# Attention buffers in three copies, loop bodies of three items, values projected one item ahead

## The diff under test

The loop bodies hold three items and the loops make 18 turns in place of nine. All buffers of attention have three copies: those of two get a third, and the loaded context and the turned input, six copies in one buffer before, are in three each (a load of context goes out four items ahead in place of six). The distance and mask buffers move into a tensor that is free in those stages. The values are projected one item ahead, into the `back` bank, in the middle of the body; the turned output moves into the `front` bank, at the end of the body. With that the waits change: VectorE waits for the values' projection ahead of the division, in place of ScalarE's copy of the turned output; ScalarE waits for the last projection into `front`, copies the turned output after both exponentials in place of between them; TensorE waits for `vpad_ready` of its own item ahead of the values' product in place of the item before at the end of the body. Matmuls, exponentials and vector operations are as many and as large as before.

```diff
-        kv6 = sb("kv6", [P, 6, P])
-        xcT = sb("xcT", [P, 2, P])
+        kv3 = sb("kv3", [P, 3, P])
+        xcT = sb("xcT", [P, 3, P])
...
-        ex = sb("ex", [P, 2, NH * P])
+        ex = sb("ex", [P, 3, NH * P])
...
-        T_ps, q_ps, v_ps = front[:, 0:P], front[:, P:2 * P], front[:, 3 * P:4 * P]
+        T_ps, q_ps, oT_ps = front[:, 0:P], front[:, P:2 * P], front[:, 3 * P:4 * P]
         pv_ps, mT_ps = back[:, 0:2 * P], back[:, 2 * P:2 * P + 64].bitcast(BF16)
-        oT_ps, o_ps, tr_ps = back[:, 0:P], back[:, P:2 * P], back[:, 2 * P:4 * P]
+        o_ps, v_ps, tr_ps = back[:, 0:P], back[:, P:2 * P], back[:, 2 * P:4 * P]
...
         def no(I):
-            return 6 * I[0] + I[1]
+            return 3 * I[0] + I[1]
...
-            turns = 9
+            turns = 18
             for n in range(start, first):
                 peeled(n)
             with eng.Fori(0, turns) as t:
-                for k in range(first, first + 6):
+                for k in range(first, first + 3):
                     body((t, k), lambda k: True)
-            for n in range(first + 6 * turns, stop):
+            for n in range(first + 3 * turns, stop):
                 peeled(n)
...
# the queue that loads
-                    if s < 4 and has(6):
-                        sp.wait_ge(S["vproj_ready"], nth("vproj_ready", s, no(I)))
+                    if s < 4 and has(4):
+                        sp.wait_ge(S["vproj_ready"], nth("vproj_ready", s, no(by(I, 1))))
                         sp.sem_inc(S["sp_step"], 1)
-                        load_ctx(by(I, 6))
+                        load_ctx(by(I, 4))
...
# TensorE, body
                     if has(-3):
                         pe.wait_ge(S["o_ready"], nth("o_ready", s, no(by(I, -3))))
-                    if s != 3 and has(-4):
-                        pe.wait_ge(S["oT_ready"], nth("oT_ready", s, no(by(I, -4))))
                     if s != 3 and has(-5):
                         pe.wait_ge(S["x_done"], nth("x_done", s, no(by(I, -5))))
+                    if has(0):
+                        pe.wait_ge(S["vpad_ready"], nth("vpad_ready", s, no(I)))
                     pe.sem_inc(S["pe_step"], 1)
                     if has(-2):
                         values(by(I, -2))
...
                     if has(-2):
                         by_row(by(I, -2))
-                    if s != 3 and has(-3):
-                        pe.transpose(oT_ps, o_sb[:, slot(by(I, -3), 2), :], ident).then_inc(S["oT_out"], 1)
                     if s != 3 and has(-4):
-                        pe.matmul(o_ps, oT[:, slot(by(I, -4), 2), :], wm[:, 3, :], start=True, stop=True
+                        pe.wait_ge(S["oT_ready"], nth("oT_ready", s, no(by(I, -4))))
+                        pe.matmul(o_ps, oT[:, slot(by(I, -4), 3), :], wm[:, 3, :], start=True, stop=True
                                   ).then_inc(S["wo_ready"], 1)
+                    if has(1):
+                        project_v(by(I, 1))
...
-                    if has(-1):
-                        pe.wait_ge(S["vpad_ready"], nth("vpad_ready", s, no(by(I, -1))))
                     pe.sem_inc(S["pe_step"], 1)
+                    if s != 3 and has(-3):
+                        pe.wait_ge(S["o_ready"], nth("o_ready", s, no(by(I, -3))))
+                        pe.transpose(oT_ps, o_sb[:, slot(by(I, -3), 3), :], ident).then_inc(S["oT_out"], 1)
                     if has(4):
                         turn(by(I, 4))
                     if has(3):
                         project(by(I, 3))
-                    if has(0):
-                        project_v(I)
...
# ScalarE, body
                     if has(0):
                         exps(I, 0)
+                        exps(I, 1)
+                    front_written(I, has)
                     if s != 3 and has(-3):
-                        copy_out(by(I, -3), lambda k: has(-3 + k))
-                    if has(0):
-                        exps(I, 1)
+                        copy_out(by(I, -3))
...
# VectorE
-                    if s != 3 and has(-3):
-                        dve.wait_ge(S["oT_ready"], nth("oT_ready", s, no(by(I, -3))))
-                    if s != 3 and has(-4):
+                    if has(1):
+                        dve.wait_ge(S["vproj_ready"], nth("vproj_ready", s, no(by(I, 1))))
+                    elif s != 3 and has(-4):
                         dve.wait_ge(S["wo_ready"], nth("wo_ready", s, no(by(I, -4))))
...
-                        keys(by(I, 2), lambda k: has(2 + k))
-                    if has(-1):
-                        values_in(by(I, -1))
+                        keys(by(I, 2))
...
                     if has(-2):
                         divide(done)
+                    if has(1):
+                        values_in(by(I, 1))
```

More of the change, by code:

```diff
@@ L119, in build @@
         qs = qk[:, 3, 0:3 * P].rearrange("p (a n) -> p a n", a=3)
[L121 to L124, removed]
-        ex = sb("ex", [P, 2, NH * P])
-        ffb = sb("ffb", [P, 2, NH * P], BF16)
[L128 to L132, removed]
+        vpad = sb("vpad", [P, 3, HG, P])
+        negmax = sb("negmax", [P, 3, NH])
+        mparts = sb("mparts", [P, 3, P], BF16)
+        mT = sb("mT", [P, 3, P], BF16)
+        ex = sb("ex", [P, 3, NH * P])
+        ffb = sb("ffb", [P, 2, NH * P], BF16)
+        rec = sb("rec", [P, 3, NH])
+        pv_sb = sb("pv_sb", [P, 3, 2 * P])
+        o_sb = sb("o_sb", [P, 3, P])
+        oT = sb("oT", [P, 3, P])
+        y_sb = sb("y_sb", [P, 3, P])
         work = qk[:, :, :]
@@ L136, in build @@
         qT = ffb[:, 1, :].rearrange("p (a n) -> p a n", a=4)
[L137 to L141, removed]
         xqT = sb("xqT", [P, 4, P + 2])
@@ L150, in build @@
         logs = xT_all[:, :, 0:NC]
+        h_flat = h_all[:, :, :].rearrange("p a n -> p (a n)")
+        bias_a, bias_b = 20 * P, 20 * P + 18 * NC
+        dist4 = h_flat[:, bias_a:bias_b].bitcast(BF16).rearrange("p (b c n) -> p b c n", b=3, c=4)
+        mask4_raw = h_flat[:, bias_a:bias_a + 12 * NC].bitcast(I32).rearrange("p (b c n) -> p b c n", b=3, c=4)
+        mask4_u8 = h_flat[:, bias_a:bias_a + 3 * NC].bitcast(U8).rearrange("p (b c n) -> p b c n", b=3, c=4)
+        mask4 = h_flat[:, bias_a + 12 * NC:bias_b].bitcast(BF16).rearrange("p (b c n) -> p b c n", b=3, c=4)
+        biasf = h_flat[:, bias_b:bias_b + 3 * NC].rearrange("p (b n) -> p b n", b=3)
+        bparts = h_flat[:, bias_b + 3 * NC:bias_b + 3 * NC + 9 * NC // 2].bitcast(BF16).rearrange(
+            "p (b m n) -> p b m n", b=3, m=3)
         wconv = h_all[:, 0:12, :].rearrange("p a n -> p (a n)").rearrange("p (k n) -> p k n", k=3)
@@ L190, in build @@
         z = nc.dram_tensor("z", [NZ, P], F32, kind="Internal").ap()
-        names = """consts_in weights_in stage_w_in u_out ctx_in0 ctx_in1 ctx_in2 ctx_in3 ctx_in4 ctx_in5 bias_in0 bias_in1 pe_step b_out0 b_out1 b4_in0 b4_in1 b4_in2 b4_read u_in0 u_in1 u_in2
-            y_out0 y_out1 y_in0 y_in1 y_in2 y_in3 moe_w_in out_done stage_go sq_in sq_out dve_step setup_dve setup_pe
+        names = """consts_in weights_in stage_w_in u_out ctx_in0 ctx_in1 ctx_in2 bias_in0 bias_in1 bias_in2 pe_step b_out0 b_out1 b_out2 b4_in0 b4_in1 b4_in2 b4_read u_in0 u_in1 u_in2
+            y_out0 y_out1 y_out2 y_in0 y_in1 y_in2 y_in3 moe_w_in out_done stage_go sq_in sq_out dve_step setup_dve setup_pe
             xn_ready T_ready xcT_ready proj_ready vproj_ready vpad_ready q_ready k_ready bln_ready
@@ L204, in build @@
         USES.update({n: [0, 1, 2, 3] for n in ("xn_ready", "xbo_ready")})
-        USES.update({f"ctx_in{b}": [0, 1, 2, 3] for b in range(6)})
+        USES.update({f"ctx_in{b}": [0, 1, 2, 3] for b in range(3)})
         USES.update({n: [0, 1, 3] for n in ("bias_ready",)})
-        USES.update({n: [1, 3] for n in ("bias_in0", "bias_in1")})
-        USES.update({n: [0] for n in ("bln_ready", "biasf_ready", "bleft_ready", "bias2_ready", "bias3_ready", "b_out0", "b_out1", "b4_in0", "b4_in1", "b4_in2", "b4_read")})
+        USES.update({n: [1, 3] for n in ("bias_in0", "bias_in1", "bias_in2")})
+        USES.update({n: [0] for n in ("bln_ready", "biasf_ready", "bleft_ready", "bias2_ready", "bias3_ready", "b_out0", "b_out1", "b_out2", "b4_in0", "b4_in1", "b4_in2", "b4_read")})
         USES.update({n: [3] for n in ("eps_ready",)})
         USES.update({n: [0, 1, 2, 4] for n in ("oT_out", "oT_ready", "wo_ready")})
-        USES.update({n: [4] for n in ("u_in0", "u_in1", "u_in2", "y_out0", "y_out1")})
+        USES.update({n: [4] for n in ("u_in0", "u_in1", "u_in2", "y_out0", "y_out1", "y_out2")})
         USES.update({n: [10, 11, 12, 13] for n in ("f_T", "f_xT")})
@@ L229, in slot, with nth_dma @@
             return I[1] % m
[L231 to L235, removed]
+        def nth_dma(name, s, I, per=1):
+            b = slot(I, 3)
+            before = USES[f"{name}{b}"].index(s) * len(range(b, NB, 3))
+            return 16 * per * (before + I[0] + I[1] // 3 + 1)
         def bc(ap, n):
@@ L359, in load_ctx @@
```

(115 more changed lines are left out.)

7 lines of the change are left out of this document (2 added, 5 removed).

## The computation

```
x = x + L0_xattn(layernorm(x), ctx, ctx, distances)   # stage 0: bias -log(distance) on the scores
x = x + L0_ffn(layernorm(x))
x = x + L1_xattn(layernorm(x), ctx, ctx, mask)        # stage 1: mask
x = x + L1_ffn(layernorm(x))
x = x + L2_xattn(layernorm(x), ctx)                   # stage 2: causal
x = x + L2_ffn(layernorm(x))
x = x + L3_xattn(layernorm(x), ctx, ctx, mask)        # stage 3: mask, no output projection
x = x + L3_ffn(layernorm(x))                          # stage 4: causal self-attention; then top-2 of 8 experts
# in each attention, for every head:
q = x @ Wq.T + bq; k = ctx @ Wk.T + bk; v = ctx @ Wv.T + bv
out = softmax(q k^T / sqrt(8) + bias) @ v;  y = concat(out) @ Wo.T + bo
```

## Baseline

| | before |
|---|---|
| time, median of 3 (lowest to highest) | 3188.92 us (3175.95 to 3193.15) |
| time of the profiled execution, and its span | 3186.81 us, 3185.0 us |
| busy: TensorE matmul, weight load | 2477.9 us (78%), 1825.2 us (57%) |
| busy: VectorE, ScalarE, GpSimd | 2058.8 (65%), 1525.3 (48%), 737.2 us (23%) |
| matmuls, as many weight loads | 46829 |
| exponentials of attention (L975), two an item, five stages | 640 |
| mean of one exponential, of one reduction to the maxima (L1338) | 1031 ns, 1166 ns |

### Its profile

One profiled execution on the slowest core, in us unless ns is written; L12 is line 12 of the kernel. 1 busy time (PEld: TensorE's weight loads), 2 busy tenths in 40 slices (PEclk: granted clock), 3 DMA queues, 4 the chain that ended last, 5 costly groups with the idle time before them and its releaser, 6 DMA issues.

```text
span 3185.0 us, 120706 instructions
## 1 busy us (share of the span) xinstructions
PE 2477.9 (78%) x46829; PEld 1825.2 (57%) x46829; DVE 2058.8 (65%) x5678; ACT 1525.3 (48%) x3530; POOL 737.2 (23%) x999
## 2 busy tenths in 40 slices
PE   2888886599997997899989599972988863239993
PEld 1766665377774443677754377751766652227773
DVE  5666666878885776788842499976766656602223
ACT  4555455366663343566654266656544443213331
POOL 1333320044440000000000233320000004755552
PEclk9999997599999999999989699995999995569997
DMA  8333333122231000000000011122000011112215
GB/s 224 86 78 82 78 81 141 26 57 61 58 98 63 0 0 10 12 12 12 12 1 1 18 27 25 26 67 66 24 23 22 22 52 51 46 51 74 60 42 171
DMA packets 247960, 163.59 MB, mean 51 GB/s; under 512 B 135892, under 2 KB 221818, under 8 KB 246662
## 3 DMA queue, kind: packets, MB, share of 16 engines
q1 hardware_dynamic: 238470, 145.67, 17.2%
q0 software_dynamic: 9216, 13.88, 1.3%
HBM read 107.89 MB, written 56.82 MB: 52 GB/s over the span
## 4 chain that ended last, share of the span: by engine, by line
PE 60%; ACT 11%; issue 11%; DVE 9%; POOL 4%; SPq 2%; DMA 2%; ACTq 1%; DVEq 0%; POOLq 0%
PE ps L586 10%; PE ps L607 9%; ACT ex L975 8%; PE ps L760 6%; PE ps L579 5%; PE ps L892 4%; PE ps L882 4%; POOL slots L1871 4%; DVE negmax L1338 3%; PE ps L592 3%; PE ps L616 2%; PE ps L547 2%; PE ps L829 2%; PE ps L838 2%; PE ps L551 2%
## 5 line engine op out<-in xcount | busy, mean ns | idle before, releaser
L975 ACT ACTIVATE ex<-ps 120x1024 f32<-120x1024 f32 (+1 forms) x640 | 651.7, 1031 | 464.3 <-PE ps L592 464.3
L1338 DVE TENSOR_REDUCE negmax<-ps 128x8 f32<-128x960 f32 (+1 forms) x640 | 746.3, 1166 | 142.9 <-PE ps L551 137.8
L607 PE MATMUL ps<-ex,vpad 120*32 120x128 f32 (+1 forms) x10240 | 356.4, 280 | 57.7 <-ACT ex L975 33.0
L586 PE MATMUL ps<-qk 32*120 32x128 f32 (+1 forms) x10240 | 380.7, 281 | 21.7 <-issue 21.5
L607 PEld LDWEIGHTS ps<-ex,vpad 120*32 120x32 f32 (+1 forms) x10240 | 275.0, 111 | 141.5 <-issue 140.5
L1822 POOL TENSOR_SCALAR ffb<-ffb 128x480 bf16<-128x480 int32 (+1 forms) x128 | 232.4, 1816 | 497.1 <-PE ps L592 371.1
L586 PEld LDWEIGHTS ps<-qk 32*120 32x120 f32 (+1 forms) x10240 | 329.6, 186 | 27.4 <-issue 26.9
L1871 POOL DMA_INDIRECT slots<-xw,slot_of x128 | 132.0, 1031 | 587.4 <-DVEq L1718 546.0
L1377 DVE RECIPROCAL rec<-ps 128x16 f32<-128x16 f32 x256 | 66.0, 258 | 304.7 <-ACT oT L967 304.5
L1322 DVE SCALAR_TENSOR_TENSOR qk<-ps,cols,cpack 128x480 f32<-128x480 f32 (+1 forms) x320 | 228.9, 715 | 38.7 <-ACT qk L956 38.7
L1159 ACT ACTIVATE ex<-ps 128x512 f32<-128x512 f32 x160 | 95.5, 597 | 278.9 <-PE ps L882 278.9
(11 more groups left out here) (245 smaller groups left out, 4910.9 us busy)
## 6 DMA issues: line engine op xcount, KB each, us to landing
dist<-b_dram SPq DMA_DIRECT2D x256, 90.0 KB, 2.2
kv<-in_ctxT SPq DMA_DIRECT2D x256, 60.0 KB, 1.8
ffb<-in_mask SPq DMA_DIRECT2D x256, 60.0 KB, 1.9
slots<-xw SPq DMA_DIRECT2D x1, 10560.0 KB, 30.9
h_all<-slots SPq DMA_DIRECT2D x40, 264.0 KB, 2.7
z<-xw SPq DMA_DIRECT2D x1, 8192.0 KB, 25.6
b_dram<-bparts SPq DMA_DIRECT2D x64, 90.0 KB, 2.0
w_sb<-in_L_W SPq DMA_DIRECT2D x2, 2048.0 KB, 10.2
```

Of the source, the lines that this page charges most:

```text
L586: pe.matmul(bank(I, g)[:, k * P:(k + 1) * P], kblk[of, slot(I, 3), k * nk:(k + 1) * nk], qs[of, slot(I, 3), :], start=False, stop=False, s ...
L607: mm = pe.matmul(pv_ps[of, b * P:(b + 1) * P], vpad[0:nk, j, 2 * k + b, of], ex[0:nk, j, h * P:(h + 1) * P], start=b == 0 and k == 0, stop ...
L975: act.activation(ex[0:nk, slot(I, 2), c * 1024:(c + 1) * 1024], pair_of(I, c)[0:nk].rearrange("p a n -> p (a n)"), ACT.Exp).then_inc(S["e_ ...
L1338: dve.tensor_reduce(negmax[:, slot(I, 2), 2 * HG * c:2 * HG * c + 2 * HG].rearrange("p (b a) -> p b a", b=2), pair_of(I, c)[:, :, 0:HG * n ...
```

## A guess before measuring

TensorE was taken to set attention's pace, with its loop fetched anew in stages 0 and 4. 3189 - 50 (stage 4) - 35 (stage 0) - 10 (waits) + 10 (turns) = 3104 us; predicted 3105 us, range 3050 to 3160 us.

## On the chip

Faster: a run takes 4.6% less time than it did.

The changed kernel took 3042.44 us (median of four, 3041.58 to 3043.61), the kernel before 3191.03 us beside it (3175.95 to 3194.57): a ratio of 0.954, with a 95% interval of 0.951 to 0.957. That is faster by 149 us; the forecast was 3105 us, with a range of 3050 to 3160 us.

The account below looks back on a forecast made before the run.

Parts of the forecast that it names:

- The fetch as the reason: TensorE's six-item attention loop is fetched anew each turn in stages 0 and 4; three-item bodies bring fetches to stage 2's level.
- Stage 4, 50 us: Attention stage 4: items go from 5.9 to 5.05 us; 64 items would save 56 us, of which 50 is taken.
- Stage 0, 35 us: Attention stage 0: an item takes 6.7 us; with more matmuls and a bias exchange, 0.55 us an item is saved, 35 us.
- The waits, 10 us: Waits moved off VectorE and ScalarE free little, as TensorE's order stays as long: 10 us saved over all stages.
- Nine more turns a stage, 10 us: Nine more loop turns in each of five stages cost some tenths of a microsecond each, about 10 us added.
- The way to the other side: Each turn is fetched however short its body: 18 more turns at 6.1 us, about 3299 us; chance of slower 0.07.

## Review

### Why the prediction was too high

**Main cause.** The gain is mostly TensorE's loop, which is no longer fetched anew while it turns. With the bodies set back to six items and all else of the change kept, the kernel took 3147 us in place of 3042: 105 us, 66 of them in stage 0 and 41 in stage 4, none in the other three stages, and the packets of the instruction queue rose from 95 to the 219 of the kernel before. Where such a body starts over, TensorE stood about 3 us with nothing in the profile to hold it. The second part is VectorE's wait for ScalarE ahead of the division: a wait of that kind put back cost 42 us with short bodies and 36 us with bodies of six. Both undone together gave 3183 us, where the kernel before took 3194. Eleven microseconds, by the one trace of each in stage 4, are left without a shown cause.

**The fetch as the reason, right.** The prediction read from the instruction queue that a six-item body is fetched in each turn of stages 0 and 4 (88 and 50 packets) and not in stage 2 (13), and that a body of three would not be. The changed kernel moved 12, 13 and 11 packets in stages 0, 4 and 2. Bodies of nine made stages 1, 2 and 3 stall too (74 to 79 packets each, 22 to 59 us), though nothing else of them changed: it is the length of the body, not the stage's own transfers. The reading "in each of its turns" was wrong for stage 4: its long stalls lie twelve items apart, at every second start of a turn.

**Stage 4, 50 us, nearly right.** The stage became 58 us shorter. The way was to take the spacing of an undisturbed item (5.05 us) against the mean of a window (5.9 us). It came near in part by luck: both figures were low. Over the whole stage the items lay 6.08 us apart (382.8 us over 63), and the undisturbed ones between two stalls 5.15 on the mean; these give 59 us. And all 50 us were put down to the loop, which gave 41; 17 us stayed gained with bodies of six, and belong to the rest of the change.

**Stage 0, 35 us, half of what it was.** This is the step that failed most. The prediction guessed 0.55 us an item there, because stage 0 has more matmuls and an exchange of the bias, in place of reading the undisturbed spacing as it did in stage 4. Stage 0 became 71 us shorter, 66 by the loop. The trace of the kernel before had the size; these are two values' products in its chain of waits in stage 0, away from a start of the loop:

```profile
365.38 1.08 PE ps L607 x32
...
370.90 1.08 PE ps L607 x32
```

They are 5.52 us apart, and the mean item took 80 / 12 = 6.67 us: 64 times the difference is 73 us. Other such pairs of that chain lie up to 5.92 us apart, which gives 48 us, so the trace bounded the term by 48 and 73 us, both above the 35 taken. After the change the mean item takes 5.6 us (352.8 us over 63). Stage 0 paid at each of the eight times that its loop started over, with several gaps and a spell of the lower clock, while stage 4 paid at four.

**The waits, 10 us, about a quarter of what they gave.** The argument was that TensorE's order stays as long and that the by-key scores wait for the next maxima anyway. With everything of the change but the short bodies the kernel took 47 us less than the one before (3147 against 3195), and 36 of them went when VectorE's wait was put back. The step looked at the by-key scores and overlooked the values' product, which waits for the division too. With the wait put back on short bodies the idle time of TensorE ahead of that product rose by 14 to 15 us in each of stages 0, 1 and 2 (in stage 2 from 6.4 to 21.3), while that ahead of the by-key scores fell by 2 to 3 us; stages 1 and 2 became 11 us longer each. VectorE stood 305 us ahead of its reciprocals before, 237 with the new waits on bodies of six, and 195 after the whole change.

**Nine more turns a stage, 10 us, nothing.** Stages 1, 2 and 3, which do not stall, took 326.2, 319.9 and 311.6 us with 18 turns and 327.5, 318.7 and 311.1 us with nine.

**The way to the other side.** Each turn fetched however short would have given some 3299 us by the prediction's sum, which counts stages 0 and 4 alone. Loops that are fetched in every stage do cost time (bodies of nine items took 3241 us), but with bodies of three no turn was fetched.

Added up by stage, the misses are 36 us in stage 0, 8 in stage 4, 10 for the turns and about 6 in stages 1 and 2 (16 gained there, 10 forecast for the waits in all stages): 60 of the 63 us between 3105 and 3042.

### What to carry to other kernels

A loop on TensorE with hundreds of matmuls a turn can cost fetches: compare the packets of the instruction queue between stages that run as many items, and look for idle time marked "issue" where a turn begins. Price such a stall for each stage from that stage's own undisturbed spacing against its mean over the whole stage, since the gap at the turn is only part of it. An engine whose idle time looks harmless is not off the path when, in program order behind its wait, it makes or frees what the pacing engine needs next; go through every wait of the pacing engine, not the one that comes to mind.

### What the runs showed of the hardware

Whether TensorE's loop is fetched again depends on its length, with a step in all stages but one. An item is 129 matmuls and as many weight loads in stages 1, 2 and 4, and 161 of each in stage 0 (counted in the timelines). Bodies of 774 and 966 such instructions turned 18 times without fetches; a body of 1548 turned without them in stage 2; bodies of 1932 (stage 0) and 2322 (stage 2 with nine items) were fetched in their turns. The packets were of 16 KB (88 for 1.44 MB).

The Trainium skill, "Runtime: NRT & Kernel Launch", section "Instruction fetch mechanics", gives TensorE an instruction memory of 2048 instructions filled in blocks of 16 KiB. The packets agree with the blocks. The step comes near that many instructions but a little under it: with the waits and branches of the trace counted in, a body of about 1620 turned without fetches in stage 2 and one of about 2010 was fetched in stage 0. The section also says that a taken branch out of the current two pages forces a fetch before work goes on; the bodies of three to six items here are longer than two such blocks, and those that turned without a fetch speak against it for this engine.

One thing fits neither the step nor the page: stage 4 with a body of 1548 was fetched, in every second turn, in the kernel before and with bodies of six in the changed one (50 and 52 packets), where stage 2 with as many instructions was not (13 and 15). What sets them apart, the place of the loop in the program or what is read ahead past its end, was not tried.

Behind the stalls of about 3 us at the turn the granted clock was at the lower of its two levels: 0.50 from 261.2 to 264.6 us with bodies of six, where TensorE had stood idle for 2.98 us up to 260.7, and the 32 matmuls of the values' product there took 1.94 us in place of 1.08. In windows of 80 us of stages 0 and 4 it was 0.96 with bodies of six and 1.00 with bodies of three.
